# A decoder layer on eight cores: plain float32 multiplications in place of split float32r products

### What is the reference?

```python
# 1: gated linear attention, 8 heads of 32
q, f, i = x @ Wq, x @ Wf, x @ Wi
q = q * sigmoid(q); k = 1 - sigmoid(f); g = log_sigmoid(f)
S = exp(g_t) * S + k_t v_t^T;  o_t = (q_t * scale) @ S        # per head, over the 256 tokens
o = o * rsqrt(mean(o * o) + eps) * g_weight;  out = o @ Wo
# 2: cross attention, 16 heads of 64, INNER = 1024
k, v = split(context @ w_kv);  q = x @ w_q
attn = softmax(q k^T * scale);  out = relu((attn v) @ w_out1) @ w_out2;  out = layernorm(out) * gamma
# 3: experts, the best 2 of 8 for each token
gates, idx = top_k(softmax(x @ gate_w + gate_b), 2)
out = sum over the two of gate * (relu(x @ w1[e] + b1[e]) @ w2[e] + b2[e])      # hidden size 512
```

### Which lines change?

Every product becomes one plain float32 multiplication, and no weight or activation is split. ScalarE (for hidden activations of the experts VectorE) copies a result from PSUM once, and nothing is subtracted. Cross attention's weights now have places of their own and are loaded in pieces during linear attention; the experts' first layer is loaded during cross attention, the second layer at its old place in the order. The tiles with the experts' biases have 128 rows, cleared once by GpSimd, where they had 3, and the matmul that adds a bias uses all 128 rows. The gather of the first blocks' rows no longer waits for the last heads of cross attention.

```diff
-def product(nc, out, w, m, w_at, m_at, first, last):
-    nc.tensor.matmul(out, w_at(w.hi), m_at(m.hi), start=first, stop=False, skip_group_check=True)
-    nc.tensor.matmul(out, w_at(w.hi), m_at(m.lo), start=False, stop=False, skip_group_check=True)
-    return nc.tensor.matmul(out, w_at(w.lo), m_at(m.hi), start=False, stop=last, skip_group_check=True)
+def multiply(nc, out, w, m, first, last):
+    return nc.tensor.matmul(out, w, m, start=first, stop=last, skip_group_check=True)
...
 # linear attention, SyncE
-            sp.wait_ge(use_ready, (B - 1) * NU + KT * PER_C + 1)
-            following.load(sp)
+            following.load_context(sp)
+            following.load_pieces(sp, 0, 2)
             for i in range(B - 2):
...
+                following.load_pieces(sp, 2 * i + 2, 2 * i + 4)
...
 # linear attention, ScalarE and VectorE
-                nc.scalar.activation(flat(xT.hi[:]), ps[:, 0], ACT.Copy).then_inc(xT_hi, 1)
+                nc.scalar.activation(flat(xT[:]), ps[:, 0], ACT.Copy).then_inc(xT_made, 1)
-            def x_rest(n):
-                ve.wait_ge(xT_hi, n + 2)
-                dve.tensor_tensor(flat(xT.lo[:]), ps[:, 0], flat(xT.hi[:]).bitcast(F32), ALU.subtract).then_inc(xT_lo, 1)
...
 # cross attention's weights
-    def round_piece(self, act, n):
-        _, split, at = self.pieces[n]
-        act.wait_ge(self.loaded[n], 16)
-        self.nc.scalar.activation(at(split.hi), at(split.raw), ACT.Copy).then_inc(self.w_hi, 1)
-    def rest_piece(self, engine, n):
-        _, split, at = self.pieces[n]
-        engine.wait_ge(self.w_hi, n + 1)
-        engine.tensor_tensor(at(split.lo), at(split.raw), at(split.hi).bitcast(F32),
-                             ALU.subtract).then_inc(self.w_lo if n < self.needed["v"] else self.out_lo, 1)
+    def load_pieces(self, sp, first, last):
+        for n in range(first, last):
+            src, to = self.pieces[n]
+            sp.dma_start(to, src).then_inc(self.loaded[n], 16)
...
 # cross attention's scores
-                    for wpart, mpart in ((qT.hi, kT.hi), (qT.hi, kT.lo), (qT.lo, kT.hi)):
-                        for j in range(2):
-                            rows = slice(DH * j, DH * j + DH)
-                            mm = nc.tensor.matmul(score[:, 2 * (p % 2) + j, tt, :],
-                                                  wpart[rows, p, tt * P:tt * P + P], mpart[rows, p, :],
-                                                  start=(wpart is qT.hi and mpart is kT.hi), stop=(wpart is qT.lo),
-                                                  tile_position=(DH * j, 0), skip_group_check=True)
+                    for j in range(2):
+                        rows = slice(DH * j, DH * j + DH)
+                        mm = nc.tensor.matmul(score[:, 2 * (p % 2) + j, tt, :], qT[rows, p, tt * P:tt * P + P], kT[rows, p, :],
+                                              start=True, stop=True, tile_position=(DH * j, 0), skip_group_check=True)
...
 # cross attention, SyncE: the experts' weights
             residual(0)
+            experts.load(sp, 0)
             router.store_biases(sp)
+            experts.load_biases(sp)
...
             sp.wait_ge(unit_ready, number(B - 1, "v3") + 1)
-            sp.wait_ge(router.bias_stored, 16 * 2 * router.PARTS)
-            experts.load(sp)
-            sp.wait_ge(*heads_done)
-            experts.load_biases(sp)
+            experts.load(sp, 1)
...
 # the experts' weights and biases
-        self.b1_rows = self.low.tensor("b1_rows", [router.PARTS, NE, HID], BF16)
+        self.b1_rows = self.low.tensor("b1_rows", [P, NE, HID], BF16)
...
-    def round_piece(self, act, n):
-        _, split, e = self.pieces[n]
-        act.wait_ge(self.loaded[n // self.together], 16 * self.together)
-        self.nc.scalar.activation(split.hi[:, e], split.raw[:, e], ACT.Copy).then_inc(self.w_hi, 1)
-    def rest_piece(self, engine, n):
-        _, split, e = self.pieces[n]
-        engine.wait_ge(self.w_hi, n + 1)
-        engine.tensor_tensor(split.lo[:, e], split.raw[:, e], split.hi[:, e].bitcast(F32), ALU.subtract).then_inc(self.layer_lo[n // self.NE], 1)
...
 # the experts' blocks
                 for kt in range(KT):
-                    mm = product(nc, to, xbT, W1, lambda t, kt=kt: t[:, b % 2, kt, :],
-                                 lambda t, kt=kt: of_expert(t, e, kt), False, kt == KT - 1)
+                    mm = multiply(nc, to, xbT[:, b % 2, kt, :], of_expert(W1, e, kt), False, kt == KT - 1)
...
                 for k in range(HT):
-                    mm = product(nc, to, hT, W2, lambda t, k=k: t[:, b % 2, k, :],
-                                 lambda t, k=k: of_expert(t, e, k), False, k == HT - 1)
+                    mm = multiply(nc, to, hT[:, b % 2, k, :], of_expert(W2, e, k), False, k == HT - 1)
...
 # VectorE ahead of and among the first blocks
-            weights.rest_piece(ve, 8)
-            weights.rest_piece(ve, 9)
...
-            rows_rest(2)
-            weights.rest_piece(ve, 10)
             last_element["blocks"]()
             last_element["slots"]()
-            weights.rest_piece(ve, 14)
```

More of the change, by code:

```diff
@@ L154, in linear_attention_pass @@
         low = Region(nc, "g_", shared.start, shared.middle)
-        high = Region(nc, "g_", following.late_weights, shared.late)
         names = ["wf", "wq", "wi", "wo"]
-        W = {n: Split(sb, n, [P, KT, D]) for n in names}
+        W = {n: sb(n, [P, KT, D]) for n in names}
         g_cols = sb("g_cols", [P, KT])
@@ L619, in _ @@
                 cross_scores(B - 1, c)
-            for n in range(following.BEFORE):
-                following.round_piece(act, n)
-            output_round(B - 1)
+            copy_output(B - 1)
             finish.append(lambda: normalise(B - 1))
@@ L875, in __init__ @@
         self.pieces = []
-        for src, split, first, last in ((rows(w_kv), self.wkv, 0, INNER), (rows(w_q), self.wq, 0, INNER),
-                                        (rows(w_kv), self.wkv, INNER, 2 * INNER)):
-            self.pieces += [(src[:, k, first:last], split, (lambda t, k=k, first=first, last=last: t[:, k, first:last])) for k in range(KT)]
-        self.pieces += [(rows(w_out1), self.w1, lambda t: t[:]), (rows(w_out2), self.w2, lambda t: t[:])]
-        self.needed = {"k": KT, "q": 2 * KT, "v": 3 * KT}
@@ L882, in __init__ @@
-        self.w_hi = sems.enter_context(nc.semaphore("c_w_hi"))
-        self.w_lo = sems.enter_context(nc.semaphore("c_w_lo"))
-        self.out_lo = sems.enter_context(nc.semaphore("c_out_lo"))
-        self.loaded = [sems.enter_context(nc.semaphore(f"c_w_loaded{n}")) for n in range(len(self.pieces))]
-    def load(self, sp):
-        for to, src, loaded in ((self.c_in, self.context, self.c_loaded), (self.x_in, self.x, self.x_loaded)):
-            sp.dma_start(to[:], src[0].rearrange("(t p) d -> p t d", p=P)).then_inc(loaded, 16)
-        for n, (src, split, at) in enumerate(self.pieces):
-            sp.dma_start(at(split.raw), src).then_inc(self.loaded[n], 16)
@@ L906, in cross_attention_pass, with load_rows, wait_for @@
+    def load_rows(self, sp):
+        sp.dma_start(self.x_in[:], self.x[0].rearrange("(t p) d -> p t d", p=P)).then_inc(self.x_loaded, 16)
+    def load_pieces(self, sp, first, last):
+        for n in range(first, last):
+            src, to = self.pieces[n]
+            sp.dma_start(to, src).then_inc(self.loaded[n], 16)
+    def wait_for(self, pe, kind):
+        for n in self.needed[kind]:
+            pe.wait_ge(self.loaded[n], 16)
 def cross_attention_pass(nc, block, sems, shared, weights, router, experts, x, context, gamma, x_out, finish_before, before):
@@ L915, in cross_attention_pass @@
     B, T, D = x.shape
-    INNER = weights.wq.hi.shape[2]
+    INNER = weights.wq.shape[2]
     DH = 64
@@ L966, in copied_by @@
             return "ACT" if unit in ("v0", "v2") else "DVE"
-        return None
-    def read_by(unit, engine):
-        if copied_by(unit):
-            return copied_by(unit) == engine
-        return engine == "DVE" or unit not in UNROUNDED
+        return "DVE" if unit in ("z", "l", "r") else "ACT"
     def number(n, unit, engine=None):
         before = ORDER[:ORDER.index((n, unit))]
-        return len(before) if engine is None else len([u for _, u in before if read_by(u, engine)])
+        return len(before) if engine is None else len([u for _, u in before if copied_by(u) == engine])
     def drained_at(n, unit):
         if copied_by(unit) == "ACT":
-            return unit_hi, number(n, unit, "ACT") + 1
-        return unit_lo, number(n, unit, "DVE") + 1
+            return act_read, number(n, unit, "ACT") + 1
+        return dve_read, number(n, unit, "DVE") + 1
     def bank_of(n, unit):
@@ L998, in cross_attention_pass @@
         kT, qT = weights.kT, weights.qT
-        w_lo, out_lo, pieces = weights.w_lo, weights.out_lo, weights.pieces
         ident, neg_half = shared.ident, shared.neg_half[:, 0:TT]
@@ L1004, in cross_attention_pass @@
         PT = sb("PT", [P, 2, 4, T])
```

(118 more changed lines are left out.)

344 lines of the change are left out of this document (120 added, 224 removed).

### What does the profiler show before the change?

How to read it: one execution, slowest core, us unless ns; L and a number is a source line. 1 busy time by engine, 2 the same in 40 slices (tenths; PEclk the granted TensorE clock), 3 DMA queues, 4 the chain that set the end, 5 groups by cost and what they waited for, 6 DMA issues and landing times.

```text
span 525.5 us, 8679 instructions; the slowest of 8 cores (517.2 to 525.5 us)
## 1 busy us (share of the span) xinstructions
PE 420.2 (80%) x2850; PEld 331.9 (63%) x2850; DVE 347.2 (66%) x857; ACT 227.7 (43%) x581; POOL 182.3 (35%) x282
## 2 busy tenths in 40 slices
PE   3396978875488999999999999966647799999900
PEld 3265757653487689767986698736425577777700
DVE  2969697872466845888488838889896255433334
ACT  6322231421387851774268425868212233333203
POOL 4300201010154520446035513466764535443202
PEclk9789897979599999999999999998568899999955
DMA  7731222134830001100110001894121212111052
GB/s 191 186 92 28 49 75 52 51 80 128 272 95 2 0 2 44 40 22 32 32 41 1 22 22 41 254 316 137 51 80 52 72 46 64 54 56 45 7 158 81
DMA packets 36470, 40.38 MB, mean 77 GB/s; under 512 B 4963, under 2 KB 31844, under 8 KB 36425
## 3 DMA queue, kind: packets, MB, share of 16 engines
q1 hardware_dynamic: 33452, 32.46, 21.6%
q0 software_dynamic: 2976, 7.38, 4.4%
HBM read 25.60 MB, written 11.47 MB: 71 GB/s over the span
## 4 chain that ended last, share of the span: by engine, by line
PE 47%; DVE 20%; ACT 5%; DMA 3%; issue 3%; POOL 1%; another core or an unknown queue 1%; SPq 1%; DVEq 0%; ACTq 0%; POOLq 0%
PE c_ring L68 5%; PE c_ring L69 5%; PE c_ring L70 5%; PE c_score L1214 4%; PE c_ring L1249 3%; PE c_ring L1237 3%; PE e_yps L68 3%; PE e_hps L68 3%; PE e_hps L70 2%; PE e_yps L69 2%; PE e_yps L70 2%; DVE c_top L1495 2%; PE e_hps L69 2%; DVE e_w_lo L1959 2%; PE e_tps L2133 2%
## 5 line engine op out<-in xcount | busy, mean ns | idle before, releaser
L1131 POOL TENSOR_SCALAR c_E<-c_E,c_recip 128x256 f32<-128x256 f32 x128 | 59.0, 479 | 65.9 <-DVE c_recip L1501 65.9
L1409 ACT ACTIVATE c_E<-c_score,c_bias 128x256 f32<-128x256 f32 x128 | 59.0, 483 | 0.0
L2249 DVE TENSOR_TENSOR e_hT_lo<-e_tps,e_hT_hi 128x512 fp32r<-128x512 f32 x23 | 15.9, 691 | 41.1 <-ACT e_hT_hi L2206 34.1
L2058 POOL DMA_INDIRECT expert_shares<-e_y_sb,e_xb x23 | 25.0, 1087 | 51.5 <-DVE e_y_sb L2257 51.0
L1237 PE MATMUL c_ring<-s_ident,c_E 128*128 128x128 f32 x256 | 35.9, 280 | 7.4 <-POOL c_E L1131 6.0
L1495 DVE TENSOR_REDUCE c_top<-c_score 128x4 f32<-128x1024 f32 x32 | 39.0, 1219 | 3.2 <-PE c_score L1214 2.9
L1237 PEld LDWEIGHTS c_ring<-s_ident,c_E 128*128 128x128 f32 x256 | 27.9, 142 | 16.7 <-POOL c_E L1131 11.6
L1249 PE MATMUL c_ring<-c_PT,c_V 128*64 128x256 f32 x256 | 33.8, 390 | 0.7 <-DVE c_PT L1478 0.4
L363 POOL TENSOR_TENSOR g_rms<-g_msq,s_neg_half 128x2 f32<-128x2 f32 x4 | 2.8, 695 | 91.0 <-DVE g_msq L772 91.0
L2200 ACT ACTIVATE e_h_f<-e_hps 128x512 f32<-128x512 f32 x23 | 13.7, 597 | 40.5 <-PE e_hps L70 33.8
L464 PE MATMUL g_grp<-g_level_x,g_level_k 128*128 128x256 f32 x128 | 29.4, 379 | 0.0
(11 more groups left out here) (302 smaller groups left out, 1358.7 us busy)
## 6 DMA issues: line engine op xcount, KB each, us to landing
e_w_raw<-in_L_ffn_w_dram SPq DMA_DIRECT2D x16, 512.0 KB, 10.2
dispatched_rows<-s_unfilled SPq DMA_DIRECT2D x1, 3036.0 KB, 15.6
c_wkv_raw<-in_L_xattn_w_kv_dram SPq DMA_DIRECT2D x4, 512.0 KB, 10.2
e_share<-expert_shares SPq DMA_DIRECT2D x8, 256.0 KB, 6.2
g_level_x<-g_level_q SPq DMA_DIRECT2D x16, 96.0 KB, 2.3
g_x_in<-in_x_dram SPq DMA_DIRECT2D x4, 256.0 KB, 4.0
g_base_x<-g_base_f SPq DMA_DIRECT2D x16, 64.0 KB, 2.0
g_level_x<-g_level_q SPq DMA_DIRECT2D x16, 64.0 KB, 2.1
```

Source lines behind the costliest of these rows:

```text
L1131: ins = nc.gpsimd.tensor_scalar(e, e, recip[:, p % 4, j, tt:tt + 1], 1.0, ALU.mult, ALU.mult)
L1409: ins = nc.scalar.activation(E[:, p % 4, j, tt, :], score[:, 2 * (p % 2) + j, tt, :], ACT.Exp, bias=bias[:, p % 4, j, tt:tt + 1], scale=SCALE,
L2058: nc.gpsimd.indirect_dma_start(shares, bass.IndirectOffsetOnAxis(xb[:, b % XB, D:D + 1].bitcast(I32), 0), y_sb[:, b % YB, :], None, bounds ...
```

### How fast was the old version?

| what | value |
|---|---|
| time, median of 3 runs | 525.6 us (524.18 to 525.86) |
| profiled execution: its own time | 527.18 us |
| profiled execution: span of its slowest core | 525.5 us |
| spans of the eight cores | 517.2 to 525.5 us |
| mean granted TensorE clock of that core | 0.906 |
| busy: TensorE, VectorE, ScalarE, GpSimd | 420.2, 347.2, 227.7, 182.3 us |
| TensorE on the chain that ended last | 47% of the span |
| VectorE on it | 20% |

### What was expected?

TensorE was taken to bound most of the kernel, other things the gaps between stages. From 525.5 us, +36 us of dearer products and -27 us of loads, splitting work and shorter drains gave about 535 us, between 519 and 551.

### Faster or slower?

Faster: a run takes 4.3% less time than it did.

| what | before | after |
|---|---|---|
| time, median | 525.13 us (524.18 to 525.86) | 502.82 us (500.94 to 503.96) |
| ratio, with 95% interval | | 0.9573 (0.9535 to 0.961) |
| span of the profiled, slowest core | 525.5 us | 502.1 us |
| TensorE matmul records; busy | 2850; 420.2 us | 2280; 437.4 us |
| VectorE busy | 347.2 us | 263.7 us |

The account below looks back on a forecast made before the run.

Parts of the forecast that it names:

- A plain 256-column multiplication was to take 0.43 us where the split product took 0.36: TensorE's products: two records of 0.215 us replace three matmuls 0.12 us apart, so each 256-column product costs 0.07 us more.
- 36 had been forecast for all stages: Growth over cross attention's products, the experts, the score pairs and linear attention: +19, +13, +3 and +1 us.
- The experts' blocks were to grow by 13 us: Expert blocks: the equivalent of 8 256-column products per block, 184 in 23 blocks, each 0.07 us dearer, +13 us.
- The start of the experts was to get 14 us shorter: Around the experts' start: weight subtractions on the chain (3.50 and 2.27 us in two places), rounding, late load, smaller subtractions: 14 us off.
- Loading cross attention's weights early was to take off about 11 us: Cross attention's start: weights load once linear attention's buffers are free, 9.08 us on the chain, then rounding; early loading saves 11 us.
- Linear attention was to gain nothing, +1 us: Linear attention: 64 dearer products, but time shared with VectorE, which loses its subtractions; +1 us.
- Cross attention was to grow by 19 us of products and 3 us of scores: Cross attention: 272 products at 0.07 us more, +19 us; 32 score pairs, +3 us if plain matmuls overlap on half the rows.

### Why was the prediction wrong: the work it priced is there, but two costs that went were missing or too small?

**Main cause.** The kernel went from 525.1 to 502.8 us because the change removed more waiting and stalling than it added work. Against the 535 us forecast, some 15 us were missed in the experts' stage, 7 in linear attention, 7 in cross attention's elements and 3 at cross attention's start. Two parts are shown by runs. Matmuls with 3-row bias weights stalled TensorE around them: with 3-row tiles put back alone the kernel took 516.8 us, 14 us more. Splitting the experts' weights, in the queues of ScalarE, VectorE and GpSimd, held up the first blocks and the last element's routing: with that work put back, on top of the late load of these weights, the kernel took 517.3 us, against 505.4 with the late load alone, 12 us more.

**A plain 256-column multiplication was to take 0.43 us where the split product took 0.36.** Right. In the expert block eight of its records take 1.72 us (0.215 each, two per multiplication). A block with 128-row biases takes 3.79 us with split products and 4.42 with plain ones, 0.63 more, where 13 us in 23 blocks (0.57 each) had been forecast. With 128-row biases in both kernels TensorE was busy for 405.9 us with split products and 437.4 with plain ones, 31.5 more, where 36 had been forecast for all stages (the mean granted clock was 0.908 and 0.948, so a little of the growth is hidden). The Trainium skill states in "FP8 and Floating Point Precision", section "TensorE Precision Notes", that a true float32 multiplication makes four passes through the array; the 0.43 us for 256 columns at 2.4 GHz, about four cycles a column, agree.

**The experts' blocks were to grow by 13 us, the price of their plain multiplications.** Wrong, and the first step that failed. A block before and a block after take 4.41 and 4.42 us. The price was about right; the sum gave the change of the bias matmuls from 3 rows to 128 no term, and this took as much off as the multiplications put on. The rows that it rested on showed distances between equal matmuls only; in a steady block of that timeline six starts come about 0.10 us late, at and behind the two matmuls marked `3*128`, 0.6 us in a block. With 3-row tiles put back the block took 5.02 us; with 128-row tiles in the old kernel, 3.79. The Trainium skill's "TensorEngine Tiling (Array Packing)", section "Key Properties", says that a change of tiling mode drains TensorE. The late weight loads around the 3-row matmuls, which start 0.07 us before the matmul ahead ends and not 0.27, look like that. That 3 rows count as another mode is an inference: no run here shows the mode itself. The score matmuls of cross attention, to which the kernel gives a tile position of 64 rows, support it: in the trace of before the first two starts behind a 128-row matmul are 0.21 and 0.22 us apart, the next 0.12.

```profile
156.89 0.28 PE L70 MATMUL c_ring<-c_xT_hi,c_wq_lo 128*128 128x256 f32 x1
157.10 0.39 PE L1214 MATMUL c_score<-c_kT_hi,c_qT_hi 64*128 64x256 f32 x2
157.32 0.28 PE L1214 MATMUL c_score<-c_kT_lo,c_qT_hi 64*128 64x256 f32 x2
157.44 0.28 PE L1214 MATMUL c_score<-c_kT_hi,c_qT_lo 64*128 64x256 f32 x2
```

**The start of the experts was to get 14 us shorter by the subtractions, the rounding, the late load and the smaller subtractions.** About right in size and in its main term. The split work measured 12 us by the run that put it back, the late load 2 to 3. Besides the waits for a subtraction itself, VectorE reached the centring, normalisation and routing of the last element late, which shows as TensorE's 6.7 us for the routing's mask, and ScalarE's eight roundings in a row, 7.7 us, stood ahead of its copy of a block's rows.

**Loading cross attention's weights early was to take off about 11 us, because the load is on the chain and the rounding comes behind it.** The size of the stretch is near (-12.0 us with its larger products in it), but most of the reason is not, so the size owes something to luck. The load weighed so much because ScalarE had to round the loaded weights before it copied linear attention's last output. With the late load alone put back the kernel took 507.7 us, 5 us more and not 9 to 11: TensorE now does the last output's work while the weights arrive and waits 0.9 to 4.0 us on the eight cores. The other 7 us are left for the rounding by subtraction: in before's trace TensorE waits 11.0 us for the squares behind the first two roundings, and five more, 5.6 us together, stand on the chain between the copies of the keys and queries. No run put this rounding back alone.

**Linear attention was to gain nothing, +1 us.** Wrong: it became 6.5 us shorter. In before's trace TensorE waits about 3.1 us for the low part of the output in each of three elements, 9.4 us in all. The subtraction itself is short, but it stands in VectorE's order behind work for the next element: ScalarE's copy of the high part, 0.60 us from 74.83, was done at 75.4 us, and VectorE's subtraction, of 0.68 us, starts at 79.36. The granted clock falls behind the wait. The windows around two of these places, before and after (stretch, us; busy us and records of TensorE, its weight loads, VectorE, ScalarE, GpSimd; granted clock; DMA share; GB/s):

```profile
76.00:85.00 9.00, 5.84 (x26) 5.22 (x27) 6.80 (x19) 1.00 (x2) 0.00 (x0) 0.62 0.36 85
104.00:112.00 8.00, 4.88 (x22) 4.30 (x23) 7.03 (x21) 0.31 (x1) 0.69 (x1) 0.60 0.35 83
```

```profile
73.70:80.00 6.30, 6.24 (x31) 4.90 (x32) 5.67 (x17) 1.00 (x2) 0.41 (x1) 1.00 0.36 86
98.00:106.00 8.00, 5.54 (x23) 3.88 (x24) 6.85 (x21) 0.35 (x1) 0.69 (x1) 0.95 0.37 90
```

After, the output projection follows the squares at once, and the granted clock is at or near full speed in these windows where it had been 0.62 and 0.60. So the waits cost twice: once as time, once as matmuls at 1.2 GHz (0.21 us for 256 split columns at 108 us, against 0.12). At the first of the three places the clock was low both before and after (0.76 and 0.72), and in after's last element part of the gain is given back: TensorE waits 2.46 us until 105.0, which it did not at that place before, and the clock is 0.68 from there to 110.4. The forecast took the price of this stage as shared with VectorE and did not look at what ended TensorE's waits. This part is read from the two traces; no run changed it alone.

**Cross attention was to grow by 19 us of products and 3 us of scores.** Right for the work, too high for the time. A score pair takes 1.06 us, up from 0.91, so the plain ones do overlap on half the rows, as forecast (1.01). In the steady elements the distance grew from 54.27 to 58.20 us (scores at 206.46 and 260.73; at 207.99 and 266.19), +3.9 us and not +5.5: TensorE's busy time in it grew by 5.1 us, and its gaps shrank from 1.9 to 0.8. In the last element the wait of 4.5 us for the low part of the hidden activation went down to 0.7. The stage grew by 11.2 us.

**What the ledger leaves.** The experts' stretch lost 16.1 us. By the runs, 128-row tiles take 12 us off it (129.2 us with 3 rows, 116.8 without), the split work 10.6 and the load 1.9, and the plain multiplications put back some 13 (0.63 us in about 20 steady blocks). That makes -12; the remaining 4 us were not isolated (2 us if the 128-row tiles are taken at the 14.3 us that they took off this stretch of the old kernel). The low parts of the activations and the clock are the candidates. The gather of the first blocks' rows, which no longer waits for the last heads, was not put back either, but its first issue comes 3.4 us ahead of this stretch before and 2.9 us after.

### What carries over to other kernels?

Before counting columns, read the distances between the starts of neighbouring matmuls and ask for the reason of every one that differs: a matmul with few rows can cost more than its columns, by what it does to the loads around it. Splitting operands for cheaper multiplications is not paid on TensorE alone: the rounding and subtracting stand in the engines' order of work, where they hold up whatever comes behind them, such as the last copies of the stage ahead, and are held up by whatever comes ahead of them. A load on the chain is not proof that an earlier load gives its time back; look at which engine waited for it, and what that engine had to do behind it.

### What did the runs show of the hardware that was not expected?

A matmul with 3-row weights between matmuls with 128 rows delayed three starts by about 0.10 us each, twice in a block, with split and with plain neighbours: a block of 3.79 us became 4.41, one of 4.42 became 5.02. With 128 rows the same bias matmul cost its columns (0.21 us for 512 columns and 0.11 for 256, among the plain products). With cross attention's weights loaded late again, TensorE waited for them on every core. On the three cores that waited 0.9 to 1.9 us, the next 32 matmul records took 7.1 us, as at full clock; on the five that waited 2.6 to 4.0 us they took 8.6 to 10.2 us, at a lower granted clock (0.75 to 0.91 on average from 126 to 141 us).
